# Latents to the other PSUM bank, one relu and its curve passes a quarter later

## The edit

The latents of image b + 2 are made in `M[1]` in place of `M[0]`. VectorE's low part of them (`latents_low`) goes ahead of `norms2` and `variances2` of the same quarter. In turns with even n the middle relu goes from the end of quarter 0 to quarter 1, ahead of the second exponential, and the curve passes of channels 0, 1 and 2, which stood at the end of quarter 0, in the middle of quarter 1 and at its end, stand in the middle of quarter 1 (0) and at its end (1 and 2).

```diff
 # tensor and scalar
                 if odd and p == 1 and late(b + 2):
-                    latents(b + 2, 0)
+                    latents(b + 2, 1)
 # scalar
-                if n == 0 and p == 1:
+                if not odd and p == 1 and live(b + 2):
                     relus(b + 2, 1)
                 if cur:
                     exps(n, p, 1)
...
-                if not odd and p == 0 and live(b + 2) and n:
-                    relus(b + 2, 1)
 # vector
                 if nxt:
                     maxima(n + 1, p, 0)
+                if odd and p == 1 and late(b + 2):
+                    latents_low(b + 2, 1)
+                if n == FIRST and p == 3:
+                    latents_low(1, 0)
+                if not odd and p == 1 and live(b + 2) and n:
+                    curve(b + 2, (0,))
                 if odd and p == 1 and live(b - 1):
                     norms2(b - 1, (2,))
                     variances2(b - 1)
-                if odd and p == 1 and late(b + 2):
-                    latents_low(b + 2, 0)
-                if n == FIRST and p == 3:
-                    latents_low(1, 0)
-                if not odd and p == 1 and live(b + 2) and n:
-                    curve(b + 2, (1,))
...
-                    if p == 0 and n and live(b + 2):
-                        curve(b + 2, (0,))
                     if p == 1 and live(b + 2):
-                        curve(b + 2, (2,) if n else range(CH))
+                        curve(b + 2, (1, 2) if n else range(CH))
```

## The computation

```python
g = relu(g[..., None] - shifts); g = sum(slopes * g, -1)       # per channel, 16 points
h = clip(g @ conv_w + conv_b, 0, 1)                            # (8, 256, 256)
h = concatenate([h, txt], axis=1)                              # (8, 384, 256)
xn = layernorm(h)
c_kv = xn @ W_DKV                                              # latents, 64 wide
k, v, q = c_kv @ W_UK, c_kv @ W_UV, xn @ W_UQ                  # 16 heads of 16
h = h + softmax(causal(q k^T / 4)) v @ W_O
h = h + top2_experts(layernorm(h), router_w, w1, w2) + bias    # 8 experts, 256 -> 1024 -> 256
```

## The kernel as it stood

| | |
|---|---|
| time, median of 3 | 643.97 us (642.93 to 644.31) |
| profiled execution | 644.31 us, span 642.5 us |
| busy over the span | PE 92%, DVE 64%, POOL 62%, ACT 58% |
| 140 to 180 us, of 40 us | PE 38.62, DVE 36.78, ACT 31.53, POOL 20.28; granted clock 1.00 |
| rest of the span | experts, from about 310 us |

### Its profile

The page is one execution under the profiler, slowest core; times in us unless marked ns, Lnnn a source line. Parts: engine busy times, 40 slices in busy tenths (PEclk is TensorE's granted clock), DMA queues, the critical chain, the costliest instruction groups (busy, mean ns, idle before and its releaser), DMA issues.

```text
span 642.5 us, 13178 instructions
## 1 busy us (share of the span) xinstructions
PE 588.1 (92%) x4776; PEld 488.7 (76%) x4776; DVE 409.4 (64%) x955; ACT 374.1 (58%) x817; POOL 400.0 (62%) x618
## 2 busy tenths in 40 slices
PE   1778999999999999998898999999999999999992
PEld 1444566676667666666575999999999999999992
DVE  5779798898999988687761644544544544543320
ACT  4448787877877876766531555455454545455540
POOL 4503333435656565566848699999889888887223
PEclk9879999999999999999998999999999999999997
DMA  7727766633434233461113635454445443343123
GB/s 231 198 75 182 209 201 186 201 112 102 149 102 118 82 107 95 113 216 35 50 40 108 226 107 116 117 121 117 108 117 116 116 115 89 77 92 50 17 24 34
DMA packets 66705, 75.09 MB, mean 117 GB/s; under 512 B 5944, under 2 KB 61218, under 8 KB 66640
## 3 DMA queue, kind: packets, MB, share of 16 engines
q1 hardware_dynamic: 56352, 60.73, 31.4%
q0 software_dynamic: 9504, 13.00, 11.7%
q10 hardware_dynamic: 784, 0.51, 0.3%
HBM read 31.62 MB, written 22.48 MB: 84 GB/s over the span
## 4 chain that ended last, share of the span: by engine, by line
PE 66%; ACT 10%; DVE 6%; issue 6%; SPq 4%; POOL 3%; DMA 3%; ACTq 1%; DVEq 0%; POOLq 0%
PE t_bank L1881 21%; PE bank L1896 14%; PE s_bank L1896 7%; PE bank L741 4%; SPq L417 4%; PE t_bank L705 3%; PE t_bank L800 2%; ACT pt L1036 2%; PE bank L784 2%; ACT part L1092 2%; PE t_bank L769 2%; DVE g L1311 2%; PE s_bank L1866 2%; PE bank L753 1%; PE bank L835 1%
## 5 line engine op out<-in xcount | busy, mean ns | idle before, releaser
L1841 DVE TENSOR_TENSOR hl<-h,hh 128x384 fp32r<-128x384 f32 x128 | 109.9, 865 | 147.2 <-ACT h L1804 146.9
L585 POOL TENSOR_SCALAR_AFFINE_SELECT pt<-pt 128x256 f32<-128x256 f32 x192 | 83.2, 442 | 130.2 <-ACT pt L1036 102.3
L1801 ACT ACTIVATE hh<-t_bank 128x384 fp32r<-128x384 f32 x128 | 63.0, 492 | 135.2 <-PE t_bank L1881 133.0
L1261 DVE TENSOR_REDUCE mx<-s_bank 128x2 f32<-128x256 f32 (+2 forms) x192 | 122.4, 682 | 22.8 <-PE s_bank L685 22.1
L1752 POOL DMA_INDIRECT out<-yo,xr x48 | 76.4, 1592 | 53.3 <-ACT yo L1812 42.9
L1739 POOL TENSOR_TENSOR wl<-wr,wh 128x256 fp32r<-128x256 f32 x112 | 96.6, 897 | 1.2
L1036 ACT ACTIVATE pt<-t_bank 128x512 f32<-128x512 f32 x128 | 75.5, 603 | 21.6 <-PE t_bank L705 20.2
L1881 PE MATMUL t_bank<-xh,wh 128*128 128x384 f32 x256 | 86.9, 339 | 1.0 <-DVE xl L1835 1.0
L1881 PE MATMUL t_bank<-xh,wl 128*128 128x384 f32 x256 | 86.6, 338 | 0.0
L1881 PE MATMUL t_bank<-xl,wh 128*128 128x384 f32 x256 | 86.5, 338 | 0.0
L705 PE MATMUL t_bank<-qs,ks 98*128 98x384 bf16 (+2 forms) x384 | 73.8, 274 | 3.6 <-ACT pt L1036 1.9
(11 more groups left out here) (211 smaller groups left out, 1334.3 us busy)
## 6 DMA issues: line engine op xcount, KB each, us to landing
wr<-in_w SPq DMA_DIRECT2D x16, 1024.0 KB, 6.8
qs<-part SPq DMA_DIRECT2D x96, 96.0 KB
ks<-part SPq DMA_DIRECT2D x90, 96.0 KB
slot_rows<-empty SPq DMA_DIRECT2D x4, 1560.0 KB, 9.0
xr<-slot_rows SPq DMA_DIRECT2D x16, 390.0 KB, 3.3
wr<-in_x SPq DMA_DIRECT2D x7, 768.0 KB, 5.6
out<-hid SPq DMA_DIRECT2D x8, 384.0 KB
qs<-mT ACTq DMA_DIRECT2D x62, 3.0 KB
```

The source lines that it names most:

```text
L585: pool.affine_select(out=blocks, in_=blocks, compare_op=ALU.is_ge, fill=0.0, base=0, pattern=[[0, 2], [1, P]], channel_multiplier=-1).then ...
L1261: ins = dve.tensor_reduce(mx[:, p // 2, j, 2 * (p % 2):2 * (p % 2) + 2], pair_region(s_bank, j), AX_X, ALU.max)
L1801: act.activation(hh[:, f, :], h_banks[f % NH], ACT.Gelu_apprx_tanh)
L1841: dve.tensor_tensor(hl[:, f, :], h[f % 2][:, :], hh[:, f, :].bitcast(F32), ALU.subtract).then_inc(hl_done, 1)
```

## On the chip

New time over old: 1.0112, so slower.

The changed kernel took 651.79 us (median of 4, 650.32 to 653.26), against 644.14 us (642.93 to 646.9) for the kernel before beside it: the ratio is 1.0112, with a 95% interval of 1.0086 to 1.014. Forecast was 647.3 us. The direction came as forecast, the loss was 7.65 us where 3.3 were expected.

The account below looks back on a forecast made before the run. TensorE was taken as the limit of the pipelined attention stage, busy 38.62 of 40 us. 643.97 + 3.6 (odd steps) + about zero (even steps), less some 0.3 us of waits elsewhere, gave 647.3 us, range 645.0 to 648.8.

Parts of the forecast that it names:

- the latents now share a PSUM bank with the first query projection: Odd steps: query projection L800 must wait until VectorE has read the latents (L1458), 0.56 us, some 0.6 with semaphore; six times, 3.6 us.
- leaving the old bank gains nothing: Odd steps: latent matmuls no longer wait for VectorE's residual addition, but ScalarE's copy of xnT (0.34 us) ends their wait; no gain.
- the relu's move frees nothing: Even steps, first quarter: the exponential's scores end only at 156.91 us, so the router's 0.32 us wait for cx stays.
- the even turns at zero: Even steps: relu moved into a ScalarE gap, one VectorE curve pass of about 0.75 us later, results read later still; about zero.
- a gap of ScalarE: Even steps: the relu in its new place falls into a ScalarE gap; counted within an effect of about zero.
- the 0.3 us of waits elsewhere: Deduction from the sum: some 0.3 us that a later TensorE stops waiting elsewhere.
- The strongest counter-case: Router's wait for cx goes, 6 x 0.32 = 1.9 us, earlier VectorE work hides the projection's wait: 642.0 us; chance of faster 0.08.
- does not start it sooner: Odd steps: the subtraction ahead of the statistics starts no sooner, since VectorE had already done them and was idle 0.39 us.

## Afterwards

### Why the direction was right and the size wrong

The main cause is that TensorE, the engine at the limit (38.6 of 40 us busy in the attention stage), got two new waits for VectorE per image, each of about 0.65 us (the first in six images, the second in four), together 6.4 of the 7.65 us. The prediction had foreseen one.

Foreseen, and right: the latents now share a PSUM bank with the first query projection, which must wait until VectorE has read them. From the rows of before this was worked out as 0.6 us in six images, 3.6 us. The trace after has TensorE's projection 0.62 us later in each, and the latents' bank and order changed alone gave 648.88 us against 644.17, 4.7 us. The new bank alone, with nothing else changed, gave 648.31 us against 644.72. Right too was that leaving the old bank gains nothing, as ScalarE's copy of xnT ends the latent matmuls' wait before and after (in the new bank they even start 0.1 us later in four images), and that the relu's move frees nothing: the router's wait for cx is 2.1 us in both kernels, because the exponential ahead of cx waits for its scores and not for the relu.

The step that failed was the one that put the even turns at zero, by the argument that VectorE does one curve pass of about 0.75 us later but its results are read later still, with an effect of about zero. The results of the pass are read late, but VectorE runs in order, and what stands behind the pass counts: from the end of quarter 1 on it works almost without a gap until the residual addition, and that addition releases the bank into which TensorE transposes the next image's tokens. There was almost no slack there before: the transposes of images 5 to 7 started 0.14 us behind the addition's end (171.36 to 171.50 us in image 5), those of image 4 0.29 us, and in the changed kernel they still start 0.14 us behind it (175.77 to 175.91 us). One pass more behind the last gap, 0.86 us of VectorE's time, therefore went to TensorE for the larger part, 0.65 to 0.67 us per image. Images 4 to 7 had this wait, each with 0.50 us of idle time of TensorE ahead of the transposes. The relu and the curve passes moved alone, without the latents' part, gave 647.53 us against 644.17: 3.4 us that the sum had at zero. With the second of the three passes put back ahead of VectorE's last gap, and all else of the change kept, the kernel took 647.48 us in place of 651.79. That also clears the relu's new place of this wait.

The relu was not free everywhere. In the turn that makes the tokens of image 3 it stands on ScalarE right ahead of an exponential, which came 0.43 us later, and TensorE came 0.45 us later to the transposes. The same step (0.44 to 0.46 us) is in the three other traces with the relu moved and not in the three without (0.01 us or less); no run moved the relu alone. The prediction had the relu fall into a gap of ScalarE.

Whether a later TensorE saved the 0.3 us of waits elsewhere that the sum deducted is not shown. Two of the larger old waits are the same after (2.1 us of the router for cx, 1.4 us of the projections for their parts); some smaller ones shrank (for ms from 0.8 to 0.3 us, for the routing's ohb from 0.9 to 0.3), others grew (for xnT from 0.6 to 1.2 us), and no run separates them.

The strongest counter-case was 642.0 us: with the relu gone from in front of ScalarE's copy cx, the router would wait no more. It did not happen, as the router's unchanged 2.1 us show.

One thing the prediction read rightly but stopped too soon at: that moving the latents' low part ahead of the statistics does not start it sooner. It does not (VectorE idles 1.13 us ahead of it in place of 0.39), but, as it turned out, it delays all that VectorE has behind it. With the bank put back and the early place kept the kernel stayed at 652.97 us, as TensorE then waited 5.1 us in all for the scaled rows; with the early place as the only change the kernel before became 648.29 us against 644.72. So the latents' two edits do not add: by the medians each alone costs 3.6 us and both together 4.7, and, clearer, from the latent matmuls of image 2 to those of image 7 the early place alone costs 5.18 us (in the longest of its ten runs), the bank alone 4.18 and both together 3.48. TensorE, held back 0.62 us at the projection, does not run into the rows, which with both edits are 0.6 us late and not 1.2 to 1.5.

Of the 7.65 us, 6.64 lie in the five image distances between the latent matmuls of image 2 and those of image 7, and one more projection wait (0.62 us) behind them. The remaining 0.4 us is within the spread of the runs (650.32 to 653.26) and was not followed.

### What to carry to other kernels

On an engine that works in order, ask of every moved instruction not when its result is read, but where the engine's next idle time is: all work between the two shifts by its duration, and each item of it has its own reader with its own margin. Work put ahead of the last gap was free here up to the size of the gap; of the same work behind it, 0.86 us, TensorE paid 0.65 to 0.67 us. And a faster handover (another bank, an earlier place) that leaves an engine idle until its input comes takes that idle time from everything behind it, even where the handover itself is no later.

### What the runs showed of the hardware that was not expected

The first curve pass, a `tensor_scalar` over 128x512 in SBUF, takes 0.55 us in the kernel before. In its new place it took 1.02 us, while GpSimd's additions of the bias were running. The timeline of the changed kernel:

```profile
161.74 2.29 POOL L566 TENSOR_TENSOR hid<-hid,prm 128x256 f32<-128x256 f32 x3
162.44 1.02 DVE L1317 TENSOR_SCALAR wr<-r,curve_w,prm 128x512 f32<-128x512 f32 x1
```

Two images earlier, at 89.88 us, with none of these additions about, it took 0.56 us in the same place of the program; in the other three turns with them it took 1.07, 1.01 and 1.01 us. The Trainium skill, in SBUF — State Buffer, Who interferes with whom, has VectorE and GpSimd share a pair of SBUF ports, which a `tensor_scalar` can need in its faster mode, with the loser blocked; the traces agree in that in all runs, from 60 us on, the pass took 1.00 us or more where GpSimd's additions ran beside it and 0.55 to 0.56 us where none did. It cost no time here, as it fell ahead of a gap of VectorE's. Something like it appears in the scaled rows (three `tensor_scalar` of 128x256), which took 1.26 us before and 1.58 us where the order of VectorE's work had shifted them. There the second of the three took 0.78 us beside GpSimd's `DMA_INDIRECT` (L573), where such an instruction takes 0.40 us with no GpSimd work beside it; but the first, beside the same `DMA_INDIRECT`, took 0.40 us as well, so that the cause is not shown for these.

The granted clock of TensorE dips for a few us in some profiled executions, and not in the same ones: from 303 to 306 us it was 1.00 in the kernel before, 0.80 in the changed one and 0.65 with the early low part alone (means of stretches that hold both clock levels). Times follow this: of the 36 runs of the kernel before in the experiments, the seven with a mean granted clock of 0.974 to 0.976 took 646.3 to 647.4 us, the eight at 0.984 took 642.8 to 644.6 us.
